# Node products spread over the groups of a chunk, and more edge tiles taken off the gather

## What was changed

Chunks with four tiles without a gather go from every third one (40) to two of three (80); the others have three. SyncE fetches 56 rows of a chunk and not 48. The copied columns rise from 23,224 on each of the two engines to 26,768 on VectorE and 23,816 on ScalarE; indirect gathers fall from 2,666 to 2,626. The node chain's steps stand at other places: on TensorE the node's own-row products go before the group's sum and the products of the mean after it, the output product moves into the next chunk; on VectorE counts stand between two halves of a group's copies, and the mean, first sum, join and residual at later places; ScalarE's two steps move one group later.

```diff
-PLAN = [int(c >= 4 and c % 3 == 0) for c in range(CHUNKS)]
-ROWS = 48
+PLAN = [int(c % 3 != 0 and c > 4) for c in range(CHUNKS)]
+ROWS = 56
-DVE_TURNS = ((40, 32, 32, 32, 32), (48, 44, 48, 44, 48))
-ACT_TURNS = ((40, 40, 36, 32, 20), (56, 52, 52, 44, 28))
+DVE_TURNS = ((40, 36, 32, 36, 32), (48, 48, 48, 48, 48))
+ACT_TURNS = ((36, 36, 32, 28, 20), (52, 48, 48, 40, 28))
...
# ScalarE, chunk
-                exp_relu(c, par, 2, fills=fills, later=True)
+                exp_relu(c, par, 2, fills=fills)
+                exp_relu(c, par, 3, fills=fills, later=True)
                 if par == 0:
                     node_exp(k, nd, rows)
                 if fills:
-                    fill(c, 1 - par, 2)
-                exp_relu(c, par, 3, fills=fills, later=True)
+                    fill(c, 1 - par, 3)
+                exp_relu(c, par, 4, fills=fills, later=True)
                 if par == 0:
                     node_vT(k, nd, rows)
                 if fills:
-                    fill(c, 1 - par, 3)
-                exp_relu(c, par, 4, fills=fills)
+                    fill(c, 1 - par, 4)
...
# VectorE, turn
                 for j, (e0, n) in enumerate(parts):
                     listed = addresses(1 - par, e0, n)
-                    if j == 0:
-                        node_part(c, par, q)
-                    elif j == 1 and c >= RAW and par == 0 and q == 1:
-                        node_mean(c // 2 - 1, nd, loop_self, node_rows(c // 2 - 1)[1])
+                    if c >= RAW and (q, j) == (0, 0):
+                        choose_halves(c, par)
+                    if c >= RAW and par == 0:
+                        if (q, j) == (1, 1):
+                            node_counts(k, nd, loop_self, rows)
+                        elif (q, j) == (2, 0):
+                            node_first(k, nd, loop_self, rows)
+                        elif (q, j) == (3, 1):
+                            node_s(k, nd, rows)
                     copy_columns(c, 1 - par, q, e0, listed, ends=j == len(parts) - 1)
-                if c >= RAW and par == 0 and q == 1:
-                    node_first(c // 2 - 1, nd, loop_self, node_rows(c // 2 - 1)[1])
+                if c >= RAW and par == 0:
                     if q == 1:
-                        node_counts(k, nd, loop_self, rows)
-                    elif q == 3:
-                        node_s(k, nd, rows)
+                        node_mean(k, nd, loop_self, rows)
                     elif q == 4:
                         free_output(k)
                         node_out(k, k % 2, nd, rows)
...
# TensorE, chunk
-                edge_group(c, par, loads, 0)
-                edge_group(c, par, loads, 1)
+                edge_products(c, par, loads, 0)
+                if par == 1:
+                    node_out(k, nd, rows)
+                sum_group(c, par, 0)
+                edge_products(c, par, loads, 1)
                 if par == 0:
-                    node_first(k, c * CG)
+                    node_first(k)
+                sum_group(c, par, 1)
+                if par == 0:
+                    node_second(k, c * CG)
                 edge_group(c, par, loads, 2)
                 edge_group(c, par, loads, 3)
+                edge_group(c, par, loads, 4)
                 if par == 0:
                     node_vT(k, nd, rows)
-                edge_group(c, par, loads, 4)
-                if par == 0:
-                    node_out(k, nd, rows)
```

More of the change, by code:

```diff
@@ L985, in turn @@
                 parts = parts_of(c, q)
+                k = c // 2 - 1
+                rows = node_rows(k)[1] if c >= RAW else 0
                 for j, (e0, n) in enumerate(parts):
                     listed = addresses(1 - par, e0, n)
-                    if j == 0:
-                        node_part(c, par, q)
-                    elif j == 1 and c >= RAW and par == 0 and q == 1:
-                        node_mean(c // 2 - 1, nd, loop_self, node_rows(c // 2 - 1)[1])
-                    copy_columns(c, 1 - par, q, e0, listed, ends=j == len(parts) - 1)
-                if c >= RAW and par == 0 and q == 1:
-                    node_first(c // 2 - 1, nd, loop_self, node_rows(c // 2 - 1)[1])
[L996 to L1001, removed]
-                if par == 0:
-                    k = c // 2 - 1
-                    rows = node_rows(k)[1]
+                    if c >= RAW and (q, j) == (0, 0):
[7 more added lines that the diff above has]
+                            node_s(k, nd, rows)
+                    copy_columns(c, 1 - par, q, e0, listed, ends=j == len(parts) - 1)
+                if c >= RAW and par == 0:
                     if q == 1:
-                        node_counts(k, nd, loop_self, rows)
-                    elif q == 3:
-                        node_s(k, nd, rows)
+                        node_mean(k, nd, loop_self, rows)
                     elif q == 4:
@@ L1011, in node_part, with chunk, last_chunk @@
                         node_out(k, k % 2, nd, rows)
-            def chunk(c, par, fills=True):
+            def chunk(c, par):
                 for q in range(CG):
[L1015 to L1023, removed]
+                    message_sum(c, par, q)
+                    turn(c, par, q)
+                    message_out(c, par, q)
+            def last_chunk(c):
+                k = c // 2 - 1
+                rows = node_rows(k)[1]
+                for q in range(CG):
+                    message_sum(c, 0, q, fills=False)
+                    if q == 0:
+                        choose_halves(c, 0)
+                    elif q == 2:
+                        node_counts(k, nd, loop_self, rows)
+                        node_mean(k, nd, loop_self, rows)
+                        node_first(k, nd, loop_self, rows)
+                    elif q == 4:
+                        node_s(k, nd, rows)
+                    message_out(c, 0, q, fills=False)
+                free_output(k)
+                node_out(k, k % 2, nd, rows)
             for c in range(RAW):
@@ L1042, in _ @@
             nc.vector.tensor_tensor(flag[:, 1:2], flag_f[:, :], late[0:1, :], ALU.add).then_inc(flag_ok, 1)
-            chunk(CHUNKS - 1, 0, fills=False)
+            last_chunk(CHUNKS - 1)
             dve.wait_ge(acc_ok, GROUPS - 1)
@@ L1158, in sum_group, with edge_products @@
                 last.then_inc(agg_ok, 1)
-            def edge_group(c, par, loads, q, first=False):
+            def edge_products(c, par, loads, q, first=False):
                 slot = (par + q) % 2
@@ L1180, in edge_group, with node_linear @@
                 last.then_inc(z_ok, 1)
+            def edge_group(c, par, loads, q, first=False):
+                edge_products(c, par, loads, q, first)
                 if not (first and q == 0):
                     sum_group(c, par, q, first)
-            def node_linear(k, w, rows, held, sums, summed):
+            def node_linear(k, w, rows, held):
                 pe.wait_ge(w.o, k + 1)
@@ L1188, in node_linear, with node_sums @@
                 mm(y_ps(rows), ones[:, 0:rows], b_h[:, :], start=False, stop=True)
-                pe.wait_ge(*summed)
+            def node_sums(w, rows, sums):
                 for b in range(2):
@@ L1192, in node_linear, with node_first, node_second @@
                 last.then_inc(w.yz, 1)
-            def node_first(k, groups):
+            def node_first(k):
                 r0, rows = node_rows(k)
-                node_linear(k, nd, rows, pairs[:, r0:r0 + rows],
-                            acc[0:D + 1, 2 * r0:2 * (r0 + rows)].rearrange("p (r two) -> p r two", two=2), (acc_ok, groups))
+                node_linear(k, nd, rows, pairs[:, r0:r0 + rows])
+            def node_second(k, groups):
+                r0, rows = node_rows(k)
+                pe.wait_ge(acc_ok, groups)
+                node_sums(nd, rows, acc[0:D + 1, 2 * r0:2 * (r0 + rows)].rearrange("p (r two) -> p r two", two=2))
             def node_vT(k, w, rows):
@@ L1234, in _ @@
             chunk(CHUNKS - 1, 0, (CHUNKS + 1) // 2)
+            node_out(TAIL - 1, nd, PAIR_ROWS)
             sum_group(CHUNKS, CHUNKS % 2, 0)
@@ L1246, in _ @@
                         mm(ps[0:D + 1, 2, :], S[:, 0, 0, :], hot_wide, start=True, stop=True).then_inc(slow_agg, 1)
-            node_first(TAIL, GROUPS)
+            node_first(TAIL)
+            node_second(TAIL, GROUPS)
             node_vT(TAIL, nd, PAIR_ROWS)
@@ L1252, in _ @@
                 with pe.Fori(0, CHUNKS) as m:
-                    node_linear(m, ag, FIRST_ROWS, again_h, again_tot.rearrange("p (r two) -> p r two", two=2), (ag.copied, m + 1))
+                    pe.wait_ge(ag.copied, m + 1)
+                    node_linear(m, ag, FIRST_ROWS, again_h)
+                    node_sums(ag, FIRST_ROWS, again_tot.rearrange("p (r two) -> p r two", two=2))
                     node_vT(m, ag, FIRST_ROWS)
```

## The computation

```python
h = jnp.maximum(_layernorm(x, axis=-1), 0.0)
# per edge: gather the source row, a linear layer, selu, a linear layer, sum by destination
out = jnp.concatenate([h[src], edge_attr_64], axis=1)
out = jax.nn.selu(out @ W1a + b1a) @ W1b + b1b
mean = segment_sum(out, dst) / jnp.maximum(counts, 1.0)[:, None]
# per node
y = jnp.concatenate([h, mean, u[0] for every node], axis=1)
x = x + jax.nn.selu(y @ W2a + b2a) @ W2b + b2b
```

## Baseline

| | us |
|---|---|
| device time, median of 3 | 3430.84 |
| the profiled execution's own time | 3432.01 |
| its span | 3430.2 |
| VectorE busy | 2430.1 |
| ScalarE busy | 2832.5 |
| GpSimd busy | 2564.5 |
| TensorE busy (products) | 2597.5 |
| VectorE idle before column copies, on issue | 461.7 |
| GpSimd idle before gathers, on issue | 788.4 |
| GpSimd waiting for VectorE's Z (a slot of the ring of gathered rows) | 28.6 |
| ScalarE waiting for VectorE's Z | 345.4 |

### Its profile

The page is one execution under the profiler, slowest core; times in us unless marked ns, Lnnn a source line. Parts: engine busy times, 40 slices in busy tenths (PEclk is TensorE's granted clock), DMA queues, the critical chain, the costliest instruction groups (busy, mean ns, idle before and its releaser), DMA issues.

```text
span 3430.2 us, 101081 instructions
## 1 busy us (share of the span) xinstructions
PE 2597.5 (76%) x14370; PEld 2432.2 (71%) x14370; DVE 2430.1 (71%) x26483; ACT 2832.5 (83%) x24773; POOL 2564.5 (75%) x2724
## 2 busy tenths in 40 slices
PE   5877777777777777777777777777777777777777
PEld 4777777776777777777667777777767777777776
DVE  6677777776777777777777776777777777677775
ACT  5788888888888888888888888888888888888886
POOL 6777777777777777777777777777777777777775
PEclk8555555555555555555555555555555555555555
DMA  6333333333333333333333333333333333333332
GB/s 155 63 66 67 77 68 67 66 69 77 66 67 66 72 71 68 67 66 67 79 65 67 66 67 77 68 67 66 67 77 68 67 66 67 78 68 67 66 70 43
DMA packets 164930, 241.10 MB, mean 70 GB/s; under 512 B 82427, under 2 KB 111169, under 8 KB 156128
## 3 DMA queue, kind: packets, MB, share of 16 engines
q1 hardware_dynamic: 76926, 144.38, 19.0%
q0 software_dynamic: 86912, 89.17, 14.0%
q10 hardware_dynamic: 418, 1.08, 0.1%
HBM read 227.27 MB, written 7.12 MB: 68 GB/s over the span
## 4 chain that ended last, share of the span: by engine, by line
DVE 51%; PE 23%; issue 16%; DVEq 5%; ACT 5%; DMA 1%; SPq 0%; ACTq 0%
DVE ps L895 34%; PE ps L1157 8%; PE ps L1171 7%; DVEq L884 5%; DVE S L946 5%; DVE Z L941 4%; ACT ps L664 3%; DVE hot L930 2%; PE ps L1191 2%; DVE cols L905 1%; PE ps L1208 1%; PE ps L1178 1%; PE ps L1188 1%; DVE acc L915 1%; PE ps L1207 1%
## 5 line engine op out<-in xcount | busy, mean ns | idle before, releaser
L516 POOL DMA_INDIRECT G<-message_table,idx x2666 | 2516.1, 944 | 826.9 <-issue 788.4
L664 ACT COPY ps<-pairs 128x1 f32 x23224 | 2217.6, 152 | 196.0 <-issue 131.6
L895 DVE TENSOR_REDUCE ps<-pairs 128x1 f32 x23224 | 1530.4, 151 | 467.5 <-issue 461.7
L1171 PE MATMUL ps<-W_edge,ea 65*128 65x64 f32 x6250 | 1477.6, 423 | 2.9 <-DVE flag L1042 2.5
L1171 PEld LDWEIGHTS ps<-W_edge,ea 65*128 65x128 f32 x6250 | 1409.1, 333 | 20.0 <-issue 17.2
L1157 PE MATMUL ps<-hot,S 128*65 128x32 f32 x6250 | 796.8, 295 | 758.0 <-DVE acc L915 747.9
L1157 PEld LDWEIGHTS ps<-hot,S 128*65 128x65 f32 x6250 | 736.8, 228 | 843.7 <-DVE S L946 843.0
L671 ACT ACTIVATE E<-Z,ln_alpha 128x320 f32<-128x320 f32 x625 | 349.5, 559 | 350.1 <-DVE Z L941 345.4
L941 DVE TENSOR_TENSOR Z<-G,ps 128x320 f32<-128x320 f32 x615 | 292.3, 475 | 24.3 <-PE ps L1178 20.6
L946 DVE SCALAR_TENSOR_TENSOR S<-E,ps 128x320 f32<-128x320 f32 x625 | 298.5, 478 | 7.0 <-ACT ps L672 7.0
L672 ACT ACTIVATE ps<-Z 128x320 f32<-128x320 f32 x625 | 261.9, 419 | 0.0
(11 more groups left out here) (108 smaller groups left out, 699.6 us busy)
## 6 DMA issues: line engine op xcount, KB each, us to landing
ea<-edge_t SPq DMA_DIRECT2D x125, 800.0 KB
G<-message_table SPq DMA_DIRECT2D x5904, 0.2 KB
G<-message_table,idx POOLq DMA_INDIRECT x2666
x_sb<-half_of SPq DMA_DIRECT2D x166, 84.0 KB
x_sb<-half_of SPq DMA_DIRECT2D x80, 116.0 KB
sq<-x SPq DMA_DIRECT2D x62, 50.0 KB
out<-sq SPq DMA_DIRECT2D x61, 50.0 KB
idx<-src_t SPq DMA_DIRECT2D x125, 12.5 KB
```

Of the source, the lines that this page charges most:

```text
L516: pool.indirect_dma_start(dst_rows, None, table, bass.IndirectOffsetOnAxis(idx[part][:, tile:tile + 1], 0)).then_inc(signal, 16)
L664: last = nc.scalar.copy(act_ps[:, k:k + 1], pairs[:, held_at(value, PAIRS_AT, NODES // 2)])
L895: last = nc.vector.tensor_reduce(out=dve_ps[par][:, e:e + 1], in_=pairs[:, held_at(value, PAIRS_AT, NODES // 2)], op=ALU.add, axis=AX.X)
L1171: last = mm(z_ps(slot)[:, t * D:(t + 1) * D], ea[par][0:D + 1, e0:e0 + TILE], W_edge[:, :], start=True, stop=not (offloaded and (q, t) in ...
```

## Timing with the edit

Slower: a run takes 3.4% more time than it did.

| | before | after |
|---|---|---|
| device time, median, us | 3431.58 (3430.09 to 3433.28) | 3547.51 (3545.63 to 3550.57) |
| span of the profiled execution, us | 3430.2 | 3548.7 |
| VectorE busy, us | 2430.1 | 2657.6 |
| GpSimd waiting for VectorE's Z, us | 28.6 | 145.9 |

The change makes the kernel slower: ratio 1.0339, with a 95% interval of 1.0321 to 1.0356, about 116 us.

A forecast was written before the change was run, and what follows sets the result against it. The prediction took VectorE to set the pace, GpSimd just behind: 240 us gained by the chain order against 270 us for added columns, clears and half selections, so 3430 + 30, rounded to 3462 us, between 3395 and 3520.

The forecast's parts named there:

- VectorE paces the kernel, GpSimd is just behind: Whole kernel: VectorE busy 2430.1 of 3430.2 us sets the pace; GpSimd waits for it only 28.6 us.
- the 40 gathers saved: GpSimd: 40 gathers of 1.24 us fewer, 50 us, which pays only if VectorE gets faster.
- ScalarE's and SyncE's additions fit into their slack: ScalarE's 592 more columns fit into its waits for Z, SyncE's eight more rows into its slack.
- The added columns and clears cost 270 us: VectorE: 3,544 more columns cost 260 us, wider half selections and 40 more clears 10 us.
- the 10 us put down for the clears and the wider half selections together: VectorE: wider half selections and 40 more clears add 10 us to the columns' 260 us.
- The 73 ns at which the prediction priced a column: VectorE's column copies: marginal cost of one column, from groups of 32 and 48 columns; 260 us for all added.
- The chain order gives 240 us: VectorE's node chain: two product waits, 310 us, go; some 50 and 20 us are lost again; 240 us gained.
- register loads that are exposed when the waits go: VectorE's node chain: loads that ran under the waits, about 0.4 us each place, some 50 us over 62 node tiles.
- the output product was foreseen about a microsecond late: Chunks with short turns: output product, behind the next chunk's first edge products, about a microsecond late, some 20 us.
- The sum, plus 30 us: VectorE's balance: -240 + 270, so 3430 + 30, rounded to 3462 us; slower had chance 0.60.
- The strongest way to the other side: VectorE: all 310 us of waits return, columns cost 66 ns, 234 us; about 3365 us. Chance of faster: 0.28.

## Afterwards

### Why the prediction was wrong, and why the kernel is slower

The main cause: VectorE, which sets the pace, was given 3,544 more columns to copy, with address loads, clears and wider half selections to go with them, and they cost more than the new chain order gives back. The new load with the old order took 3741.95 us against 3432.95 us, 309 us more; the new order on top of it gave 194 us back; that leaves 115 us, where 116 us were measured. With 3,544 columns left out on VectorE alone the changed kernel took 3377.31 us, and with about a fifth of ScalarE's copies left out and SyncE's rows back at 48 it stayed at 3550.2 us.

A group below is the stretch from one Z (VectorE's addition of the gathered rows) to the next; its lengths are means over the chunks of the profiled executions. A clear is VectorE's zeroing of the fourth tile's place among the gathered rows, just ahead of Z in the second group of each chunk with four tiles.

- *VectorE paces the kernel, GpSimd is just behind.* Right. The new order at the old load ended at 3424.08 us, where VectorE waited 162.0 us for gathered rows and the chain that ended last was GpSimd for 52% of the span. At the new load GpSimd's waits for VectorE rose from 28.6 to 145.9 us, so the 40 gathers saved bought nothing.
- *ScalarE's and SyncE's additions fit into their slack.* Right: with more taken away from both than had been added the kernel took 3550.2 us, as long as with it.
- *The added columns and clears cost 270 us.* The term was too small: 309 us. What failed is the 10 us put down for the clears and the wider half selections together; they cost some 54 us. A clear is 0.11 us of work, but the load of the next copies' addresses into registers does not start before it has ended. With the new load and the old order a second group with 48 columns took 6.37 us with a clear and 5.36 us without, in odd chunks. In even chunks the clear cost nothing, 8.73 against 8.75 us, as VectorE waited 2.90 us there for the mean's product anyway. So 40 clears in odd chunks cost about 1 us each, where 20 had cost 0.56 us each before (with 32 columns): 28 us more. The half selections took 4 us more of busy time, and the issue time ahead of them rose from 74.3 to 96.1 us. That leaves about 255 us for the columns, 72 ns each, by this estimate. The 73 ns at which the prediction priced a column was right.
- *The chain order gives 240 us.* The term was too large: 194 us. The wait for the mean's product went but for 2.2 us. But in even chunks it had covered the address loads behind the clears, and now they show: a second group with 48 columns and a clear takes 6.79 us, one without 5.82 us. With the clears put one group earlier the second groups of even chunks became 33 us shorter. The prediction had counted on register loads that are exposed when the waits go, about 0.4 us at each place, but not on loads that a clear holds back. And the output product was foreseen about a microsecond late in chunks with short turns, 20 us in all; it was 1.81 us late in 21 such chunks, 38.0 us. The other groups that lost, the first of odd chunks (17 us) and the third of even ones (10 us), stay within the 50 us that were allowed for exposed loads.
- *ScalarE's node step, one group later.* That it would be late for VectorE, by 41.2 us, was not foreseen, but it is not part of the 46 us missed: the group with the join (VectorE's step that puts the node's exp and relu together) takes 5.54 us with 48 columns and 5.07 us with 36, against 5.51 and 5.14 us with the old order at the same load. With a fifth of ScalarE's copies left out the wait became 48.6 us of issue at the same place.
- *The sum, plus 30 us.* The sum (3460 us, given as 3462) is a small difference of two large terms. Both were missed the same way, by 39 and 46 us, and the outcome of 116 us lay beyond the range. The direction was right.
- *The strongest way to the other side.* It did not come: the columns cost about 72 ns each and not 66, the clears and half selections another 54 us, and the order gave back 194 us of the 310.

The Trainium skill bears on the clear. Its page "Perfetto Trace Analysis", in the section "DVE / Act Engine Instruction", says that an instruction is pushed into a wait queue and the sequencer is then ready for the next one. The trace does not show this for the address load behind Z: the wait for the clear is Z's own, and the load still started only 0.05 us after the clear's end, in 79 of 80 groups. The section "Identifying Dependency Chains" says that an instruction with waits on several engines may have separate semaphore instructions in front of it. The trace has one ahead of Z, for TensorE's product, but it was over 0.8 to 1.1 us before Z wherever the clear stood, so it did not hold the load back. Why the load waits for the clear is not shown.

### What to carry to other kernels

When a change frees time on the pacing engine and spends it there again, run the two halves apart: one run gave 309 us and 194 us, while the difference that had been forecast, 30 us, was smaller than the error of either estimate (39 and 46 us). Before moving work between two engines that are both full, ask which one the next bound is: the new order with the old load was 0.3% faster than the kernel before, and with 3,544 more columns (15%) on the engine it had relieved the kernel was 3.4% slower than before. On an engine that loads addresses into registers, price a small instruction by the load that it holds back as well as by its busy time, and ask which wait hides it now: the same clear cost nothing in even chunks until the wait beside it was taken away.

### What was not expected of the hardware

A clear of 128x64 values takes 0.11 us on VectorE. Directly ahead of the operation that waits for it, it cost 0.75 us of the kernel's time: the load of the next 24 addresses into registers, 1.60 us long, started 0.05 us after the clear's end and not about a microsecond ahead of that operation. With all 80 clears put one group earlier, and no work left out, the kernel took 60 us less. And idle time can change its name without changing its length: with less work on ScalarE, 41.2 us booked as a wait for ScalarE and 10.0 us of "issue" came back as 2.0 us of waiting and 48.6 us of "issue" at the same instruction.
